# Local attention's score and value products in tiles of 64 rows and unpadded operands, on eight cores

**Trace summary.** The page is one execution under the profiler, slowest core; times in us unless marked ns, Lnnn a source line. Parts: engine busy times, 40 slices in busy tenths (PEclk is TensorE's granted clock), DMA queues, the critical chain, the costliest instruction groups (busy, mean ns, idle before and its releaser), DMA issues.

```text
span 464.9 us, 15173 instructions; the slowest of 8 cores (460.4 to 464.9 us)
## 1 busy us (share of the span) xinstructions
PE 432.2 (93%) x5826; PEld 365.5 (79%) x5826; DVE 415.8 (89%) x746; ACT 391.9 (84%) x834; POOL 327.0 (70%) x310
## 2 busy tenths in 40 slices
PE   0598899999999999999999999899999999999984
PEld 0366688888888888888888888788888888888872
DVE  2677999998999999999999999899999999999774
ACT  2468899889989989989988998779989979888964
POOL 3474997866887966977876888658878868557310
PEclk9998999999999999999999999899999999999999
DMA  7855010412110412110231110230410100320000
GB/s 167 264 164 138 26 41 20 160 49 69 54 60 21 154 51 66 61 58 18 86 122 65 60 58 19 66 121 24 117 47 19 41 24 25 96 68 19 19 8 18
DMA packets 15119, 32.13 MB, mean 69 GB/s; under 512 B 2172, under 2 KB 5704, under 8 KB 14408
## 3 DMA queue, kind: packets, MB, share of 16 engines
q1 hardware_dynamic: 15048, 31.15, 22.1%
HBM read 18.78 MB, written 0.56 MB: 42 GB/s over the span
## 4 chain that ended last, share of the span: by engine, by line
PE 72%; DVE 10%; ACT 8%; issue 5%; DMA 2%; POOL 1%; SPq 1%; ACTq 0%; DVEq 0%; POOLq 0%
PE ps L307 11%; PE ps L318 9%; PE ps L332 8%; PE ps L574 7%; PE ps L295 7%; PE ps L297 6%; PE ps L296 6%; PE ps L342 5%; PE ps L476 3%; DMA scb<-in_scales 2%; PE ps L312 2%; DVE ssq L1075 2%; PE ps L602 2%; DVE rprod L1139 1%; DVE cob L1199 1%
## 5 line engine op out<-in xcount | busy, mean ns | idle before, releaser
L1139 DVE TENSOR_TENSOR rprod<-ps,tab 128x1024 f32<-128x1024 f32 x96 | 116.7, 1219 | 7.9 <-PE ps L297 4.9
L1295 POOL TENSOR_TENSOR pr<-pr,rinv 128x512 f32<-128x512 f32 x48 | 50.1, 1044 | 102.3 <-DVE rinv L1070 102.3
L1261 POOL TENSOR_TENSOR qs<-rprod 128x512 f32<-128x512 f32 x96 | 122.0, 1287 | 0.0
L1277 POOL TENSOR_TENSOR qs<-qs,rr 128x512 f32<-128x512 f32 x96 | 98.2, 1044 | 6.2 <-ACT rr L734 5.6
L295 PE MATMUL ps<-wh,xl 128*128 128x512 f32 x144 | 66.8, 464 | 10.5 <-DVE wl L956 3.7
L307 PE MATMUL ps<-con,qs 128*128 128x128 f32 x384 | 58.5, 276 | 0.8 <-DVE pt L1038 0.4
L1075 DVE TENSOR_REDUCE ssq<-sq 128x16 f32<-128x1024 f32 x48 | 58.3, 1214 | 0.7
L297 PE MATMUL ps<-wh,xh 128*128 128x512 f32 x144 | 58.5, 406 | 0.0
L296 PE MATMUL ps<-wl,xh 128*128 128x512 f32 x144 | 58.4, 406 | 0.0
L318 PEld LDWEIGHTS ps<-kT,qT 128*64 128x64 f32 x1536 | 49.3, 139 | 11.0 <-issue 11.0
L744 ACT COPY qT<-ps 64x512 f32<-64x512 f32 x96 | 55.5, 578 | 0.6
(11 more groups left out here) (137 smaller groups left out, 962.8 us busy)
## 6 DMA issues: line engine op xcount, KB each, us to landing
vsh<-vnat SPq DMA_DIRECT2D x48, 192.0 KB, 2.4
raw<-in_Wqkv SPq DMA_DIRECT2D x5, 1536.0 KB, 8.8
wo<-in_Wo SPq DMA_DIRECT2D x6, 512.0 KB, 4.0
vsh<-vnat SPq DMA_DIRECT2D x36, 64.0 KB, 2.2
w<-in_W SPq DMA_DIRECT2D x6, 341.0 KB, 3.1
w<-in_W SPq DMA_DIRECT2D x6, 192.0 KB, 2.6
raw<-in_Wqkv SPq DMA_DIRECT2D x3, 256.0 KB, 6.4
raw<-in_Wqkv SPq DMA_DIRECT2D x1, 768.0 KB, 13.1
```

The lines of the kernel that those rows point to most:

```text
L1139: return nc.vector.tensor_tensor(prod[:, :, j, :].rearrange("p c (h d) -> p c h d", d=DH), ps[:, bank, :].rearrange("p (h d) -> p h d", d= ...
L1261: nc.gpsimd.tensor_tensor(qs[:, u % 2, j].rearrange("p (h s d) -> p h s d", s=2, d=HALF), prod[:, 0, j].rearrange("p (h s d) -> p h s d", ...
L1277: nc.gpsimd.tensor_tensor(q3, q3, rr[:, 8 * j:8 * j + 8].unsqueeze(2).broadcast_to([P, 8, DH]), ALU.mult).then_inc(ts["normed"], 1)
```

**Starting point.**

- median of 3 runs: 471.07 us (465.51 to 520.47)
- profiled execution, its own time: 466.65 us
- its span on the slowest core: 464.9 us (the eight cores: 460.4 to 464.9)
- granted TensorE clock, eight cores: 0.982 to 0.99 of full speed
- busy: PE, weight loads, DVE, ACT, POOL: 432.2, 365.5, 415.8, 391.9, 327.0 us
- chain of work that ended last, by engine: PE 72%, DVE 10%, ACT 8%, issue 5%

**Task.**

```python
def local_attention(q, k, v):
    b, h, n, d = q.shape
    w = WINDOW                                  # 32
    nw = n // w
    bq, bk, bv = (t.reshape(b, h, nw, w, d) for t in (q, k, v))
    bk2, bv2 = (look(bk), look(bv))             # window before + own window: 64 keys
    ...
    mask = (it < jb) | (it > jb + w) | (jb == -1)
    sim = jnp.einsum('bhwie,bhwje->bhwij', bq, bk2) * QK_SCALE
    sim = jnp.where(mask, -jnp.finfo(sim.dtype).max, sim)
    attn = jax.nn.softmax(sim, -1)
    out = jnp.einsum('bhwij,bhwje->bhwie', attn, bv2)
    return out.reshape(b, h, n, d)

for i in range(DEPTH):                          # 6
    x = attn_layer(shift_tokens(x), Wqkv[i], q_scale[i], k_scale[i], Wo[i]) + x
    x = ffn_layer(shift_tokens(x), ln_g[i], ln_b[i], W1[i], b1[i], W2[i], b2[i]) + x
```

**Change tried.**

- Scores: each product of 128 rows by 64 stationary columns becomes two of 64 rows by 32 columns, one for each head, both with 64 moving columns; their tiles of the array alternate between the upper and lower rows.
- Values: each product of 128 rows with 64 moving columns becomes two of 64 rows with 32 moving columns (64 stationary columns as before). They run in two blocks (`first_window_values`, `other_window_values`), and other matmuls stand between the two.
- `qT` and `pt` have no zeros any more. The turned queries leave PSUM in one ScalarE copy of 128 partitions by 512 in place of two of 64 by 512. The turned weights leave in one ScalarE copy of 128 by 512 in place of one of 64 by 512 on ScalarE and one on VectorE.
- The product that writes the mask into the score bank stands apart (`score_masks`), in odd slots ahead of the down and value projections.
- At the start, GpSimd clears less (`zeros` and part of `vsh`, no longer `qT` and `pt`).

```diff
         def scores(u):
             l, tb, hf = unit(u)
-            nc.tensor.matmul(ps[:, SC, :], identb[:], maskb[:, int(tb > 0), :], start=True, stop=False,
-                             skip_group_check=True)
+            pe.wait_ge(ts["turned_queries_copied"], u + 1)
+            pe.wait_ge(ts["turned_keys_copied"], u + 1)
+            if u == 0:
+                pe.wait_ge(ts["zeros_set"], 1)
             for hp in range(4):
                 for w in range(4):
-                    strip = w % 2 * DH
-                    col = (hp * 2 + w // 2) * DH
-                    last = nc.tensor.matmul(
-                        ps[strip:strip + DH, SC, col:col + DH], qT[:, u % 2, hp, w],
-                        kT[:, hf, hp, tb * P + w * WIN:tb * P + w * WIN + DH],
-                        start=False, stop=True, skip_group_check=True, tile_position=(0, strip))
+                    for e in range(2):
+                        rows, strip = e * DH, w % 2 * DH + e * WIN
+                        col = (hp * 2 + w // 2) * DH
+                        last = nc.tensor.matmul(
+                            ps[strip:strip + WIN, SC, col:col + DH],
+                            qT[rows:rows + DH, u % 2, hp, w * WIN:(w + 1) * WIN],
+                            kT[rows:rows + DH, hf, hp, tb * P + w * WIN:tb * P + w * WIN + DH],
+                            start=False, stop=True, skip_group_check=True, tile_position=(rows, strip))
             return last
 
-        def values(u):
+        def values(u, crossed):
             l, tb, hf = unit(u)
             b = u // 2
             for hp in range(4):
                 for wlo in range(2):
-                    for e in range(2):
-                        v = vnat[:, b % 2] if wlo else vsh[:, b % 3]
-                        h = hf * 8 + hp * 2 + e
+                    for a in range(2):
+                        e, rows, w = a ^ crossed, a * DH, 2 * a + wlo
+                        v = vnat[rows:rows + DH, b % 2] if wlo else vsh[rows:rows + DH, b % 3]
+                        h, col = hf * 8 + hp * 2 + e, hp * P + w * WIN
                         last = nc.tensor.matmul(
-                            ps[e * DH:(e + 1) * DH, O, hp * P:(hp + 1) * P]
-                            .rearrange("p (a w i) -> p a w i", a=2, w=2)[:, :, wlo, :],
-                            v[:, h * DH:(h + 1) * DH], pt[:, hp, wlo, e],
-                            start=True, stop=True, skip_group_check=True, tile_position=(0, e * DH))
+                            ps[e * DH:(e + 1) * DH, O, col:col + WIN],
+                            v[:, h * DH:(h + 1) * DH], pt[rows:rows + DH, hp, wlo, e],
+                            start=True, stop=True, skip_group_check=True, tile_position=(rows, e * DH))
             return last
...
-        def window_scores(slot):
-            u = slot
-            first = block_at(slot, OUT_SLOT)
+        def score_masks(slot):
+
+            u = slot
             if has(u - 2):
+                l, tb, hf = unit(u - 2)
                 after(pe, "maxima_subtracted", u - 2)
-                pe.wait_ge(ts["turned_queries_copied"], u - 2 + 1)
-                pe.wait_ge(ts["turned_keys_copied"], u - 2 + 1)
                 if u == 2:
-
-                    pe.wait_ge(ts["zeros_set"], 1)
                     pe.wait_ge(ts["masks_ready"], 2)
                     pe.wait_ge(cs["values_copied"], 1)
+                nc.tensor.matmul(ps[:, SC, :], identb[:], maskb[:, int(tb > 0), :], start=True, stop=False,
+                                 skip_group_check=True)
+
+        def window_scores(slot):
+            u = slot
+            if has(u - 2):
                 scores(u - 2).then_inc(ts["scores_ready"], 1)
...
-        def window_values(slot):
+        def first_window_values(slot):
             u = slot
             if has(u - 3):
-                pe.wait_ge(ts["lower_weights_copied"], u - 3 + 1)
-                pe.wait_ge(ts["upper_weights_copied"], u - 3 + 1)
+                pe.wait_ge(ts["turned_weights_copied"], u - 3 + 1)
                 pe.wait_ge(ts["values_copied"], u - 3 + 1)
                 pe.wait_ge(ts["values_shifted"], shifts(u - 3 + 1))
                 after(pe, "heads_copied", u - 3)
                 if u == 3:
                     pe.wait_ge(cs["keys_copied"], 1)
-                values(u - 3).then_inc(ts["heads_ready"], 1)
+                values(u - 3, 0).then_inc(ts["first_heads_ready"], 1)
+
+        def other_window_values(slot):
+            u = slot
+            if has(u - 3):
+                pe.wait_ge(ts["first_heads_ready"], u - 3 + 1)
+                values(u - 3, 1).then_inc(ts["heads_ready"], 1)
 
         def turn_keys(slot):
             u = slot
             if has(u - 1):
                 pe.wait_ge(ts["normed"], 2 * (u - 1) + 2)
-                after(pe, "lower_weights_copied", u - 3 + 1)
-                after(pe, "upper_weights_copied", u - 3 + 1)
+                after(pe, "turned_weights_copied", u - 3 + 1)
                 turn(T0, qs[:, (u - 1) % 2, 1]).then_inc(ts["keys_turned"], 1)
 
         def centre(slot):
@@ -609,16 +614,19 @@
                 project_keys(slot)
                 project_values(slot)
                 chunk_projections(slot)
+                score_masks(slot)
                 window_scores(slot)
                 turn_weights(slot)
                 up_gates(slot)
                 chunk_step(slot)
                 turn_queries(slot)
+                first_window_values(slot)
                 up_values(slot)
                 turn_keys(slot)
-                window_values(slot)
+                other_window_values(slot)
             else:
                 project_keys(slot)
+                score_masks(slot)
                 down_projection(slot)
                 project_values(slot)
                 window_scores(slot)
@@ -626,14 +634,15 @@
                 turn_queries(slot)
                 out_projection(slot)
                 chunk_step(slot)
-                window_values(slot)
+                first_window_values(slot)
                 centre(slot)
+                other_window_values(slot)
                 turn_keys(slot)
 
-        for lag, step in ((0, variance), (0, window_scores), (0, turn_weights), (0, up_gates), (0, turn_queries),
-                          (0, up_values), (0, turn_keys), (0, window_values), (0, last_back), (1, window_scores),
-                          (1, down_projection), (1, out_projection), (1, turn_weights), (1, centre), (2, variance),
-                          (1, window_values), (2, turn_weights), (2, up_gates), (2, up_values), (2, window_values),
+        for lag, step in ((0, variance), (0, score_masks), (0, window_scores), (0, turn_weights), (0, up_gates), (0, turn_queries),
+                          (0, first_window_values), (0, up_values), (0, turn_keys), (0, other_window_values), (0, last_back), (1, score_masks), (1, window_scores),
+                          (1, down_projection), (1, out_projection), (1, turn_weights), (1, centre), (1, first_window_values),
+                          (2, variance), (1, other_window_values), (2, turn_weights), (2, up_gates), (2, first_window_values), (2, up_values), (2, other_window_values),
                           (2, last_back), (3, out_projection), (3, down_projection), (3, centre), (4, variance),
                           (4, up_gates), (4, up_values), (5, down_projection), (4, last_back), (6, last_back)):
             step(NU + lag)
@@ -670,11 +679,8 @@
         if has(u - 3):
             act.wait_ge(ts["weights_turned"], u - 3 + 1)
             after(act, "heads_ready", u - 3)
-            if u == 3:
-                act.wait_ge(ts["zeros_set"], 4)
-                act.wait_ge(cs["zeros_stored"], 16 * 2)
-            nc.scalar.copy(keys_apart(0), ps[0:DH, T0, :].rearrange("p (g i) -> p g i", i=WIN)).then_inc(
-                ts["lower_weights_copied"], 1)
+            nc.scalar.copy(pt[:].rearrange("p g w e i -> p (g w e i)"), ps[:, T0, :]).then_inc(
+                ts["turned_weights_copied"], 1)
...
-            if u == 0:
-                act.wait_ge(ts["zeros_set"], 4)
-            for e in range(2):
-                last = nc.scalar.copy(heads_apart(u, e), ps[e * DH:(e + 1) * DH, T1, :]
-                                      .rearrange("p (g i) -> p g i", i=WIN))
-            last.then_inc(ts["turned_queries_copied"], 1)
+            nc.scalar.copy(qT[:, u % 2].rearrange("p a n -> p (a n)"), ps[:, T1, :]).then_inc(
+                ts["turned_queries_copied"], 1)
 
     def turned_keys(act, u):
 
@@ -1028,17 +1030,6 @@
                     in1=gx[0:m, j, :], op0=ALU.add, op1=ALU.mult)
             last.then_inc(ts["hidden_ready"], 1)
 
-    def weights_copied_on_vector(dve, u):
-        if has(u - 3):
-            dve.wait_ge(ts["weights_turned"], u - 3 + 1)
-            after(dve, "heads_ready", u - 3)
-            if u == 3:
-                dve.wait_ge(ts["zeros_set"], 4)
-                dve.wait_ge(cs["zeros_stored"], 16 * 2)
```

(44 more changed lines are left out.)

**Forecast.** The prediction took TensorE to set the time, busy 93% of the span and holding 72% of the chain of waits. It summed 466.65 + 10 - 5 to about 471 us, 8 times in 10 between 457 and 490.

**Effect.** New time over old: 1.1012, so slower.

The changed kernel takes 514.99 us (median of 4 runs, 514.35 to 515.76). Against the kernel before, measured beside it, the ratio is 1.1012 with a 95% interval of 1.0966 to 1.1058: 10% slower. The kernel before ran at 465.51, 471.07, 490.39 and 520.47 us there, and the ratio compares fast runs alone, as in some executions a die shows a lower granted clock and a longer time. The prediction was 471 us with a range of 457 to 490.

A forecast was written before the change was run, and what follows sets the result against it.

The forecast's parts named there:

- The step that failed: Value products: 64 pairs with half the moving columns on two tiles take about 14.5 ns each, no change in TensorE's time.
- Second block of values: Value products in each unit: entering and leaving a tiled block once more costs about 0.2 us, 10 us in 48 units.
- Scores: Score products: 64 pairs walking over four tiles take about 14.5 ns each, 0.93 us, as now: no gain on TensorE.
- Relief of VectorE and ScalarE: Copies off TensorE: VectorE loses 33.4 us, ScalarE about 28 us; with shorter chains of the last units, 5 us back.
- The rival of the prediction: Scores and values: row tiles writing one PSUM bank do not overlap, pairs stay at 29 ns; about 555 us, one in eight.

**Why the prediction was wrong.**

**Main cause, shown.** The kernel went from about 468 to 515 us because the value products were doubled in number (from 32 to 64 pairs of load and matmul in each of 48 units), and each pair costs as much as before, 29 ns. Its 64 stationary columns set that pace, and not the moving columns that the change halved. With two tiles at work, the pace was 29, 22 and 15.7 ns for 64, 48 and 32 stationary columns, the kernel 515, 490 and 473 us. With 16 moving columns in place of 32 it stayed at 29 ns. If the two tiles work side by side all the time, that is 58, 44 and 31 ns for one tile, about 0.84 ns for each stationary column beside some 4 to 5 ns. That it is the load of these columns that takes the time is the simplest reading; the runs vary the columns only.

The Trainium skill, "TensorE: Matmul & The Clock Gate", section "LDWEIGHTS (loading the stationary operand)", says that a load takes its columns divided by 1.2 in ns, whatever the number of rows. It would be 53, 40 and 27 ns for 64, 48 and 32 columns. The runs agree: they lie 4 to 5 ns above each, and the value products cost 29 ns a pair with 128 rows and with 64.

**The step that failed.** The prediction took the 29 ns of the kernel before as the time of 64 moving columns on two tiles, and halved it with them, to 14.5 ns. In those products stationary and moving columns were both 64, so the row could not tell which of the two set the time. The kernel before with half of the moving columns of its values left out still took 29 ns a pair and 470.6 us, beside 468.2 us. The missed term is 32 pairs x 29 ns = 0.93 us per unit, 44.6 us in 48 units.

**Second block of values: right in kind, too small.** The prediction gave 0.2 us per unit, 10 us, for entering and leaving a tiled block once more. By the starts of the loads it is 0.20 us in and 0.12 us out, 0.32 us, 15 us in all. The prediction had read the ways in and out from the end of one load to the start of the next; but on the full array a load starts before the one ahead has ended (at 237.53 us in the kernel before, where the loads ahead end at 237.61), so this reading misses a part.

**The sum.** With the value part alone put back (padded weights, products of 128 rows, one block), the kernel took 466.99 us, a ratio of 0.9985 (0.9951 to 1.0019) to the kernel before. So the loss lies in the value part. One block took 1.08 us there, from its first load to that of the next step; in the changed kernel it is two blocks of 1.05 us and 0.20 us to enter the second, 1.22 us more per unit and 58.6 us in 48 units. TensorE's busy time grows near that, from 428.9 to 485.1 us, 56.2 us. Its idle time in the span falls from 36.8 to 27.5 us, and that gives 46.9 us, the difference of the two spans (465.7 and 512.6).

**Scores: right, by way of the number of tiles.** The prediction took 58 ns for a pair on one tile and 14.5 ns on four tiles in turn, and no gain. The pace was 13.2 ns, against 28 ns before. By the starts of the next steps the block takes 1.03 us (253.48 to 254.51) in place of 1.08, 2.4 us less in 48 units.

```profile
232.01 1.01 PEld L318 LDWEIGHTS ps<-kT,qT 128*64 128x64 f32 x32 [0.23 <-issue]
233.09 0.42 PEld L307 LDWEIGHTS ps<-con,pr 128*128 128x128 f32 x4
```

The scores keep 64 moving columns, and these take long too when nothing else hides them. Products of 512 moving columns on the full array came every 0.43 us in the changed kernel, 0.84 ns for each column:

```profile
30.23 0.19 PEld L454 LDWEIGHTS ps<-oT,cw 128*128 128x128 f32 x1 [0.24 <-issue]
30.66 0.19 PEld L454 LDWEIGHTS ps<-oT,cw 128*128 128x128 f32 x1 [0.24 <-issue]
```

By that, 64 moving columns are about 54 ns on one tile, an estimate, and four pairs of the new scores take 4 x 13.2 = 53 ns. So their pair is about as long on its tile as before; what paid for the doubled number is that four tiles work in turn where two did. The values had their pairs doubled as well and still use two tiles at a time. That is the difference between the two halves of the change.

**Relief of VectorE and ScalarE: not told apart.** The prediction gave 5 us back. With the values put back and ScalarE's full copy of the queries kept, ScalarE had 26.2 us and TensorE 3.3 us less to do than before the change, and the time did not change: TensorE's idle time grew by 4 us. So ScalarE's relief alone bought nothing. In the changed kernel TensorE's idle time is 5.2 us less than before the change (27.5 against 32.7 us), close to the predicted 5. It may come from VectorE's lost copies or from a TensorE so slow that the others are always ready; no run separates the two, and that the number fits may be luck. VectorE then waited 39.0 us for the projections, where it waited 4.9 us before:

```profile
L1130 DVE TENSOR_TENSOR rprod<-ps,tab 128x1024 f32<-128x1024 f32 x96 | 117.1, 1222 | 40.7 <-PE ps L291 39.0
L1139 DVE TENSOR_TENSOR rprod<-ps,tab 128x1024 f32<-128x1024 f32 x96 | 116.7, 1219 | 7.9 <-PE ps L297 4.9
```

The first line is of the changed kernel, the second of the kernel before.

**The rival of the prediction.** It held that row tiles that write the same PSUM bank do not overlap and that every pair of scores and values stays at 29 ns, about 555 us. For the values its pace came true, but not its mechanism: with all products in one row half, nothing left to take turns, they stayed at 29 ns. For the scores neither came true: they alternate between the row halves in one bank and run at 13.2 ns.

**What to carry to other kernels.**

Before cutting a matmul into smaller tiles, write down for each product its stationary columns, its moving columns and how many tiles of the array will work in turn. In these 32-bit products a pair held its tile for about 0.84 ns times the larger of the two column counts, and some ns more where the stationary ones were the larger; the pace was that time divided by the tiles in turn: 29 ns for 64 stationary columns on two tiles, 13.2 ns for 64 moving columns on four. So doubled pairs are paid for by twice the tiles in turn, or by halving the larger count; cutting only the smaller one buys nothing, and zeros there are free. The division has an end: the chunked scores, with 48 moving columns on eight tiles, came every 9 ns and not every 5. A row of a trace in which both operands have the same size cannot say which of them it prices; look for a row where they differ.

**What was unexpected of the hardware.**

- Tiles in the upper and lower rows that write different partitions of one PSUM bank overlapped. The scores alternate between the row halves and gave a pair every 13.2 ns; by the estimate above one pair takes about 54 ns on its tile, so about four were at work at once, and without overlap between the row halves there could be two at most. The Trainium skill, "TensorEngine Tiling (Array Packing)", section "Gotcha 1: PSUM Pressure", says that different row tiles cannot access the same bank at the same time. For this pattern the measurement differs from it, and the measurement decides.
- Four tiles in turn reach half the distance with 64 stationary columns too. The chunked values of the kernel before have 64 stationary and 48 moving columns; the first half of them runs on two tiles of one group of rows, the second on two tiles of another group. Their 32 loads came every (0.82 - 0.133) / 31 = 22 ns, which looks like an exception to the 29 ns. It is a mean of two paces. The same row, read from 199.8 us to 200.08, 200.24 and 200.6 us (0.133 us is the length of one load):

```profile
199.82 0.37 PEld L376 LDWEIGHTS ps<-probs,vs 24*64 24x64 f32 x10
199.82 0.54 PEld L376 LDWEIGHTS ps<-probs,vs 24*64 24x64 f32 x22
199.82 0.82 PEld L376 LDWEIGHTS ps<-probs,vs 24*64 24x64 f32 x32
```

The last ten loads take 0.82 - 0.54 = 0.28 us, 28 ns each, and the first ten about the same (0.24 us from first to last). The twelve between them take 0.54 - 0.37 = 0.17 us, 14 ns each: there the loads of the second group of rows have begun while those of the first still run, and four tiles are at work.

So the values of the change might have cost no more than before if their products had walked over four tiles in turn: 64 pairs x 14.5 ns = 0.93 us per unit, and no second block. That is an estimate, and no run tried it. Its two row halves would write the same partitions of one bank, where the scores write different partitions and the two row groups of the chunked values different banks; whether that works, no run here shows.
